# A recommender's feature crosses: additions of the pooled sums moved from VectorE to adding transfers

**Profile.** The page is one execution under the profiler, slowest core; times in us unless marked ns, Lnnn a source line. Parts: engine busy times, 40 slices in busy tenths (PEclk is TensorE's granted clock), DMA queues, the critical chain, the costliest instruction groups (busy, mean ns, idle before and its releaser), DMA issues.

```text
span 1600.2 us, 15402 instructions
## 1 busy us (share of the span) xinstructions
PE 1471.0 (92%) x4560; PEld 839.7 (52%) x4560; DVE 1428.4 (89%) x1097; ACT 485.8 (30%) x513; POOL 1013.5 (63%) x642
## 2 busy tenths in 40 slices
PE   0168999999999999999999999999999999999999
PEld 0024555565555555565555655555555655556555
DVE  0247999989999899999999899998999999998996
ACT  0012333333332333233332323333332332333232
POOL 7778888888888778685868868686786830000000
PEclk9989999999999999999999999999999999999999
DMA  3676778967777767776787676767777666775520
GB/s 96 128 160 158 187 174 200 232 138 175 168 170 167 187 169 163 170 166 152 175 188 190 145 169 164 174 162 180 173 166 178 150 162 159 184 191 143 118 59 0
DMA packets 112621, 255.68 MB, mean 160 GB/s; under 512 B 23667, under 2 KB 54108, under 8 KB 112566
## 3 DMA queue, kind: packets, MB, share of 16 engines
q1 hardware_dynamic: 92132, 249.68, 63.6%
q0 software_dynamic: 20416, 5.43, 3.8%
q10 hardware_dynamic: 18, 0.01, 0.0%
HBM read 236.40 MB, written 18.62 MB: 159 GB/s over the span
## 4 chain that ended last, share of the span: by engine, by line
PE 67%; DVE 18%; issue 8%; POOL 2%; DMA 2%; SPq 1%; ACT 0%; DVEq 0%; POOLq 0%; ACTq 0%
PE acc L762 39%; DVE prod L548 9%; PE acc L772 9%; PE acc L768 8%; PE acc L769 8%; DVE low L568 6%; POOL emb L370 2%; PE ps_m L796 2%; DMA shift_x<-x_dram 1%; DVE cur L614 1%; PE ps_m L788 1%; PE ps_m L786 1%; SPq L247 1%; DVE cur L619 1%; PE ps_m L803 0%
## 5 line engine op out<-in xcount | busy, mean ns | idle before, releaser
L370 POOL DMA_INDIRECT emb<-in_tbl,ids_now x624 | 1005.0, 1611 | 282.4 <-issue 187.2
L762 PE MATMUL acc<-prod,w_sb 128*128 128x512 f32 (+1 forms) x2056 | 941.7, 596 | 33.9 <-DVE prod L558 18.9
L548 DVE TENSOR_TENSOR prod<-tile_x,tile_h 128x1280 f32<-128x1280 f32 x512 | 739.0, 1490 | 59.9 <-PE acc L772 32.8
L485 ACT ACTIVATE high<-prod 128x1024 fp32r<-128x1024 f32 (+1 forms) x318 | 363.7, 1144 | 934.7 <-PE acc L772 673.6
L762 PEld LDWEIGHTS acc<-prod,w_sb 128*128 128x128 f32 (+1 forms) x2056 | 389.1, 190 | 406.4 <-issue 365.7
L568 DVE TENSOR_TENSOR low<-prod,high 128x1024 fp32r<-128x1024 f32 (+1 forms) x318 | 423.4, 1332 | 1.5 <-ACT high L485 1.5
L768 PE MATMUL acc<-high,w_high 128*128 128x512 f32 (+1 forms) x700 | 403.7, 577 | 0.0
L542 DVE TENSOR_TENSOR prod<-shift_x 117x1536 f32<-117x1536 f32 x127 | 256.8, 2023 | 30.6 <-PE acc L772 27.4
L769 PE MATMUL acc<-high,w_low 128*128 128x512 f32 (+1 forms) x700 | 275.7, 394 | 0.0
L772 PE MATMUL acc<-low,w_high 128*128 128x512 f32 (+1 forms) x700 | 221.7, 405 | 39.0 <-DVE low L568 38.3
L768 PEld LDWEIGHTS acc<-high,w_high 128*128 128x128 f32 (+1 forms) x700 | 132.1, 189 | 93.0 <-issue 71.5
(11 more groups left out here) (50 smaller groups left out, 208.0 us busy)
## 6 DMA issues: line engine op xcount, KB each, us to landing
tile_x<-x_dram SPq DMA_DIRECT2D x160, 512.0 KB, 9.3
shift_x<-x_dram SPq DMA_DIRECT2D x480, 156.0 KB
tile_h<-h_dram SPq DMA_DIRECT2D x128, 512.0 KB, 7.6
emb<-in_tbl,ids_now POOLq DMA_INDIRECT x624, 2.4
h_dram<-next_h SPq DMA_DIRECT2D x32, 256.0 KB, 4.9
x_dram<-emb_t SPq DMA_DIRECT2D x30, 256.0 KB, 2.5
x_dram<-emb_t SPq DMA_DIRECT2D x32, 56.0 KB, 2.1
w_sb<-in_w SPq DMA_DIRECT2D x1, 704.0 KB, 7.8
```

The costliest lines, as they stand in the source:

```text
L370: nc.gpsimd.indirect_dma_start(out=emb[:, p, f * DIM:(f + 1) * DIM], out_offset=None, in_=tables[f], in_offset=bass.IndirectOffsetOnAxis(a ...
L485: nc.scalar.activation(high[0:rows, part, 0:slab.split, :], prod[0:rows, slot, tiles, :], ACT.Copy).then_inc(high_made, 1)
L548: last = nc.vector.tensor_tensor(prod[:, slot, :, piece:piece + PIECE], tiles[:, :, cols], h[:, u:u + 1, cols].broadcast_to([PART, XT, PIE ...
L762: last = nc.tensor.matmul(acc, w, prod[0:rows, slot, c, :], start=slab.first and c == 0, stop=slab.last and not slab.split and c == many - 1)
```

**Starting point.**

| | before |
|---|---|
| time, median of 3 | 1601.9 us |
| profiled execution: time, span | 1602.04 us, 1600.2 us |
| TensorE, VectorE busy | 1471.0 us (92%), 1428.4 us (89%) |
| ScalarE, GpSimd busy | 485.8 us (30%), 1013.5 us (63%) |
| granted clock of TensorE, mean | 0.995 |
| 39 gathers a block (624): mean of one, issue to landing | 1.611 us, 2.4 us |
| mean busy share of the DMA engines by queue: hardware, software | 63.6%, 3.8% |

**Computes.**

```python
e = jnp.stack([tbl_0[ids[:, 0]], ..., tbl_38[ids[:, 38]]], axis=1)      # 2048 x 39 x 16
z0 = jnp.einsum('bid,bjd->bdij', x0, x0).reshape(B, D, F0 * F0)          # x0 = e
cur0 = jax.nn.relu(jnp.einsum('bdk,kl->bld', z0, W0))                    # 128 channels
next_h, direct0 = jnp.split(cur0, 2, axis=1)
z1 = jnp.einsum('bid,bjd->bdij', x0, next_h).reshape(B, D, F0 * Fk)
cur1 = jax.nn.relu(jnp.einsum('bdk,kl->bld', z1, W1))
z = jnp.sum(jnp.concatenate([direct0, cur1], axis=1), axis=-1)           # over the 16 dims
h = jnp.concatenate([z, dense_ctx], axis=1)
h = jnp.maximum(h @ W_top1 + b_top1, 0.0)
h = jnp.maximum(h @ W_top2 + b_top2, 0.0)
y = h @ W_top3
```

**Patch.** The first two halvings of each result become adding transfers issued by GpSimd between the gathers: for `direct` after the gathers of fields 23 and 29, for `cur1` of the block before after those of fields 20 and 26. The second of each waits for the first. VectorE keeps the two small additions of each, now after slabs 11 and 12 and after 14 and 15. ScalarE takes the odd half's relu into a buffer of its own (`cur1_odd`) and moves half of the `direct` sums into `feat_b`. The perceptron's turn moves from the even block of a pair to the odd one, the loading of its context with it.

```diff
-STEPS = Steps(relu0_odd=1, evacuate_1=None, halve_direct=5, move_dsum=8, join_direct=10, relu1=9, relu0_even=13,
+STEPS = Steps(relu0_odd=1, evacuate_1=None, sum_direct=11, sum_cur1=14, relu1=9, relu0_even=13,
               transpose=16, evacuate=18, own_shift_1=None, l1_even_end=8, next_0=8, next_0_end=12, next_1=20)
+LAST_STEPS = STEPS._replace(sum_cur1=8, sum_direct=10)
...
+STAGES = 2
+CUR1_AT, DIRECT_AT = [20, 26], [23, 29]
...
         @block.gpsimd
...
+            def add_direct(b, stage):
+                if stage == 0:
+                    pool.wait_ge(cur0_ready, 2 * b + 2)
+                    pool.dma_start(direct[0:HALF, :], direct[HALF:, :], accum_op=ALU.add).then_inc(direct_sums, 16)
+                else:
+                    pool.wait_ge(direct_sums, SUM_SEM * b + 16)
+                    pool.dma_start(direct[0:HALF, 0:512], direct[0:HALF, 512:1024],
+                                   accum_op=ALU.add).then_inc(direct_sums, 16)
+
+            def add_cur1(b, stage):
+                if stage == 0:
+                    pool.wait_ge(cur1_both, b + 1)
+                    pool.dma_start(cur1_odd[:, :], cur1[:, :], accum_op=ALU.add).then_inc(cur1_sums, 16)
+                else:
+                    pool.wait_ge(cur1_sums, SUM_SEM * b + 16)
+                    pool.dma_start(cur1_odd[:, 0:512], cur1_odd[:, 512:1024],
+                                   accum_op=ALU.add).then_inc(cur1_sums, 16)
+
+            def sums(b, f):
+                if b >= 1 and f in CUR1_AT:
+                    add_cur1(b - 1, CUR1_AT.index(f))
+                if f in DIRECT_AT:
+                    add_direct(b, DIRECT_AT.index(f))
+
+            def gather_and_sum(p, b, rows_in):
+                for f in rest:
+                    gather(p, [f], lambda f: rows_in)
+                    sums(b, f)
...
-                gather(1, rest, lambda f: gathered[1])
+                gather_and_sum(1, 2 * g - 2, gathered[1])
...
-                    gather(0, rest, lambda f: gathered[0])
+                    gather_and_sum(0, 2 * g - 1, gathered[0])
+            for b in range(BLOCKS - 3, BLOCKS):
+                for f in rest:
+                    sums(b, f)
...
+            def relu1_odd(b, end):
+                act.wait_ge(used, end)
+                if not fixed(b, 0):
+                    act.wait_ge(feat_a_ready, b)
+                nc.scalar.activation(cur1_odd[:, :], acc1[:, :], ACT.Relu).then_inc(cur1_both, 1)
...
-            def halve_direct(b):
-                dve.wait_ge(cur0_ready, 2 * b + 2)
-                nc.vector.tensor_tensor(direct[:, 0:512], direct[:, 0:512], direct[:, 512:1024],
-                                        ALU.add).then_inc(direct_half, 1)
-
             def quarter_direct(b):
-                dve.wait_ge(direct_half, b + 1)
-                nc.vector.tensor_tensor(direct[:, 0:256], direct[:, 0:256], direct[:, 256:512],
+                dve.wait_ge(direct_sums, SUM_SEM * (b + 1))
+                nc.vector.tensor_tensor(direct[0:HALF, 0:256], direct[0:HALF, 0:256], direct[0:HALF, 256:512],
                                         ALU.add).then_inc(direct_quarter, 1)
...
-            def add_odd(b, end):
-                dve.wait_ge(used, end)
-                dve.wait_ge(cur1_even, b + 1)
-                nc.vector.scalar_tensor_tensor(cur1[:, :], acc1[:, :], 0.0, cur1[:, :],
-                                               ALU.max, ALU.add).then_inc(cur1_both, 1)
...
-                        if i == 12:
-                            mlp3(turn, cols)
+                        if i == 9:
+                            mlp3(turn, slice(0, PAIR))
...
             with pe.Fori(1, PAIRS - 1) as g:
-                body(2 * g, g - 1, blocks=2 * g, more_x=g + 1)
-                body(2 * g + 1, more_x=g + 2, odd=True)
+                body(2 * g, more_x=g + 1)
+                body(2 * g + 1, g - 1, blocks=2 * g, more_x=g + 2, odd=True)
```

More of the change, by code:

```diff
@@ L67 @@
 SLOTS, HIGHS, LAG = 4, 2, 2
-Steps = namedtuple("Steps", "relu0_odd evacuate_1 halve_direct move_dsum join_direct relu1 relu0_even transpose evacuate "
+Steps = namedtuple("Steps", "relu0_odd evacuate_1 sum_direct sum_cur1 relu1 relu0_even transpose evacuate "
                    "own_shift_1 l1_even_end next_0 next_0_end next_1")
-STEPS = Steps(relu0_odd=1, evacuate_1=None, halve_direct=5, move_dsum=8, join_direct=10, relu1=9, relu0_even=13,
+STEPS = Steps(relu0_odd=1, evacuate_1=None, sum_direct=11, sum_cur1=14, relu1=9, relu0_even=13,
               transpose=16, evacuate=18, own_shift_1=None, l1_even_end=8, next_0=8, next_0_end=12, next_1=20)
-FIRST_STEPS = Steps(relu0_odd=9, evacuate_1=10, halve_direct=13, move_dsum=17, join_direct=20, relu1=12, relu0_even=21,
+LAST_STEPS = STEPS._replace(sum_cur1=8, sum_direct=10)
+FIRST_STEPS = Steps(relu0_odd=9, evacuate_1=10, sum_direct=19, sum_cur1=None, relu1=12, relu0_even=21,
                     transpose=25, evacuate=27, own_shift_1=4, l1_even_end=12, next_0=16, next_0_end=20, next_1=24)
+STAGES = 2
+CUR1_AT, DIRECT_AT = [20, 26], [23, 29]
 def splits(slabs):
@@ L130, in cin_kernel @@
         cur1 = sb("cur1", [PART, COLS])
-        dsum = sb("dsum", [PART, PART])
+        cur1_odd = sb("cur1_odd", [PART, COLS])
         w0_sb = sb("w0_sb", [K0, len(PAIRS0), CH])
@@ L148, in cin_kernel @@
         small = sb("small", [PART, PAIR])
-        dsum_odd = small[0:HALF, 0:PART]
+        dsum = small[0:HALF, 0:PART]
         y_now = small[HALF:HALF + 1, :]
@@ L196, in cin_kernel @@
         cur1_both = sem("cur1_both")
-        cur1_half = sem("cur1_half")
-        cur1_quarter = sem("cur1_quarter")
-        direct_half = sem("direct_half")
+        direct_sums = sem("direct_sums")
+        cur1_sums = sem("cur1_sums")
         direct_quarter = sem("direct_quarter")
         direct_summed = sem("direct_summed")
-        dsum_odd_ready = sem("dsum_odd_ready")
-        feat_b_ready = sem("feat_b_ready")
+        cur1_quarter = sem("cur1_quarter")
         feat_a_ready = sem("feat_a_ready")
+        dsum_moved = sem("dsum_moved")
+        last_feat_a = sem("last_feat_a")
         context_in = sem("context_in")
@@ L219, in cin_kernel @@
         GATH_SEM = 16 * FIELDS
+        SUM_SEM = 16 * STAGES
         PAIRS = BLOCKS // 2
@@ L234, in steps_of @@
         def steps_of(b):
-            return FIRST_STEPS if fixed(b, 0) else STEPS
+            return FIRST_STEPS if fixed(b, 0) else LAST_STEPS if fixed(b, BLOCKS - 1) else STEPS
         block = ctx.enter_context(nc.Block())
@@ L338, in body @@
                     load_h(1)
+                if more_h:
+                    sp.wait_ge(made, x_free_0)
+                    load_x(x_next, 0)
                 if context is not None:
@@ L356, in body @@
                     load_x(x_next, 1)
-            body(0, context=(0, 0))
-            body(1)
+            body(0)
+            body(1, context=(0, 0))
             with sp.Fori(1, PAIRS - 1) as g:
[L361 to L364, removed]
+                at = sp.snap(g * PAIR)
+                body(2 * g)
+                body(2 * g + 1, context=(g, at))
+            body(BLOCKS - 2, more_x=False)
+            body(BLOCKS - 1, more_x=False, more_h=False, context=(PAIRS - 1, BATCH - PAIR))
         @block.gpsimd
@@ L431, in relu1 @@
                 if not fixed(b, 0):
+                    act.wait_ge(cur1_sums, SUM_SEM * (b - 1) + 16)
+                nc.scalar.activation(cur1[:, :], acc1[:, :], ACT.Relu).then_inc(cur1_even, 1)
+            def relu1_odd(b, end):
+                act.wait_ge(used, end)
+                if not fixed(b, 0):
                     act.wait_ge(feat_a_ready, b)
-                nc.scalar.activation(cur1[:, :], acc1[:, :], ACT.Relu).then_inc(cur1_even, 1)
+                nc.scalar.activation(cur1_odd[:, :], acc1[:, :], ACT.Relu).then_inc(cur1_both, 1)
             def evacuate_first():
@@ L448, in evacuate, with move_dsum @@
                                      ACT.Copy).then_inc(emb_t_ready, 1)
+            def move_dsum(pair):
+                act.wait_ge(direct_summed, 2 * pair + 1)
+                if not fixed(pair, 0):
+                    act.wait_ge(m1_done, pair)
+                nc.scalar.activation(feat_b[0:HALF, 0:PART], dsum, ACT.Copy).then_inc(dsum_moved, 1)
             def hidden1(turn, cols):
@@ L490, in _, with body @@
             act.wait_ge(weights_in, 16 * 8)
-            def body(b, more_x=True, more_h=True, turn=None, cols=slice(0, PAIR), at=None):
+            def body(b, more_x=True, more_h=True, turn=None, at=None, pair=None):
                 slabs, steps = slabs_of(b), steps_of(b)
@@ L497, in body @@
                         round_high(slabs, i, slab_at(b, 0), split_at(b))
+                    if i == 0 and not first:
+                        relu1_odd(b - 1, slab_at(b, -N0))
                     if i == steps.relu0_odd:
                         relu0(b, 1, slab_at(b, 8 if first else 0), first)
-                    if i == 6 and turn is not None:
```

(109 more changed lines are left out.)

5 lines of the change are left out of this document (removed).

**Estimate beforehand.** It took the loop from gathers over VectorE's sum to the transposes as the bound, about 103 us a block; some 9 us for each of twelve blocks, +108 us less a few, gave 1705 us, between 1640 and 1765.

**Outcome.** Run time went up by 16.2%.

The changed kernel takes 1861.86 us (median; 1853.48 to 1866.43) beside 1600.85 us of the kernel before: 1.162 times as long, interval 1.158 to 1.167. It was forecast slower, at 1705 us between 1640 and 1765; the direction holds, the size does not.

The account below looks back on a forecast made before the run.

Parts of the forecast that it names:

- Lighter work on VectorE can win about 15 us: Steady blocks, TensorE and VectorE nearly level: taking work from VectorE alone can win about 1 us a block, some 15 us.
- The relu on ScalarE and the perceptron's move cost nothing: The odd columns' relu lies in ScalarE's idle time; the perceptron's matmuls only move to a pair's other block.
- The sums come too late for VectorE, and the loop closes over the transposes: From GpSimd's gathers to VectorE's sum after slab 11 and back over TensorE's transposes: about 74 + 29 = 103 us a block.
- Some 9 us more for each of twelve blocks, 108 us in all: The twelve blocks whose sums stand between gathers: some 9 us each, +108 us, less a few in the last blocks.
- The gathers: GpSimd's queue: first gather 14.60 us, field 29's about 67 us after the start; issues and landing make some 74 us.
- The loop itself: Transposes to sum and back: about 103 us a block, against 95.8 between gather starts and about 93 in a pair's mean.
- The start: First blocks: no term of their own, only the some 9 us for each of the twelve blocks.
- VectorE stops for its sum: After slab 11 VectorE, waiting in order, stops for the `direct` sum; TensorE runs dry, delaying transposes and the next gathers.
- The other way out: Rival: lighter VectorE shrinks the first gather from 14.60 to 2 us, sums land in time: 1587 us; faster had 0.14.

**Why the forecast had the direction and missed the size.**

The change made the kernel 261 us slower (1600.85 to 1861.86 us) by two causes, which the runs took apart. First, VectorE waits for sums that stand behind the gathers in GpSimd's queue, 299.8 us in 13 blocks. Second, VectorE's new small additions of `direct` on 64 partitions are followed by a gather that GpSimd can't finish until VectorE next pauses: it is held for 38.7 to 44.5 us in twelve blocks. Either the late issue or the 64 partitions removed leaves most of the loss, both removed leave 21 us of it:

| | sums issued late (after fields 23, 29) | sums issued early (after fields 8, 14) |
|---|---|---|
| small additions of `direct` on 64 partitions | 1861.86 us (the change) | 1770.46 us |
| the same on 128 partitions | 1802.8 us | 1622.85 us |

They don't add: 180 us for the late sums alone, 148 us for the 64 partitions alone, 239 us together. The hold also makes early sums late: with the sums issued early VectorE waits 207.3 us for them on 64 partitions and 46.7 us on 128. The likely reason why the two don't add, argued and not tested by itself, is that a queue full with a held gather and an order that makes VectorE wait fill the same time. The closest pair differs in the partitions alone: with the sums early and written to the same buffer, the kernel took 1780.54 us on 64 partitions and 1622.85 us on 128.

Point by point:

- *Lighter work on VectorE can win about 15 us.* Right, and shown: with both causes removed, a steady block takes 91.0 us for 93.05 us before, and the last eleven intervals between blocks together are 16.4 us shorter (1004.4 for 1020.8 us). TensorE, busy 180.97 of 182.00 us in two such blocks, bounds it.
- *The relu on ScalarE and the perceptron's move cost nothing.* The run with both causes removed keeps relu, move and all four adding transfers, and ends at 1622.85 us; its excess lies in the first three intervals, which are 38.0 us longer than before, and not in the steady blocks. So they cost nothing there that shows.
- *The sums come too late for VectorE, and the loop closes over the transposes.* Right in kind. With the additions on 128 partitions, where no gather is held longer than before, the loop takes 106.0 us a block; forecast were 103 us. Three parts of it, as the changed kernel shows them, were near: issues of 0.94 to 1.04 us between the gathers for 1 us, 4.4 us from issue to landing for 3 us, 29.8 us from VectorE's going on to the copy of the transposed rows (878.72 to 908.54) for 29 us, where the forecast had read 31 us off the rows.
- *Some 9 us more for each of twelve blocks, 108 us in all.* This step failed, in three terms of its sum.
  - The gathers: the sum took them as long as they had been, the longest 14.60 us. In the changed kernel one of a block is held for some 44 us, GpSimd never waits for the transposes, and the block is 111.3 us in ten steady blocks for 93.05 us, 18 us longer and not 9.
  - The loop itself: without that hold it is 106.0 us, 13 us longer. Some 9 us came of setting 103 us beside 95.8 us, the longer block of a pair, as well as beside the mean of 93 us, which alone gives 10.
  - The start: the sum treated the first blocks like the others, but the first three intervals add 82 us (319.7 for 237.5 us), and still 73 us with the additions on 128 partitions (310.8 us). VectorE's longest waits, 43.36 and 27.23 us, lie there, where the gathers are behind from the start: in the kernel before, GpSimd's first wait for the transposes ends at 567 us.

  So the spans differ by 264 us: 82 us in the first three intervals, 182 us in the ten steady ones, 4 us in the last, less 4 us at the ends. By the runs, 1861.86 us is 157 us above the forecast; 98 us of that are there without the hold (1802.8 us with the additions on 128 partitions), and 59 us come with it.
- *VectorE stops for its sum.* It does, but it is not the only one to stop, and the forecast named no other: ScalarE's first relu of `cur1` in a block now waits for the first adding transfer of `cur1`, 176.3 us in 12 waits, and TensorE waits 72.8 us for ScalarE. In the block whose long gather starts at 879.42 us ScalarE went on at 867.83 and VectorE at 878.72, so there VectorE's wait is the one that ended last. What ScalarE's wait costs by itself no run shows.
- *The other way out: the first gather of a block shrinks if VectorE is lighter, and the time ends at 1587 us.* The time did not come, though a part of this did. In the changed kernel GpSimd doesn't idle ahead of a block's first gather, and that one isn't held; another is, behind the addition on 64 partitions. With both causes removed the first gather takes 1.06 to 1.80 us where GpSimd had waited for the transposes, but in six blocks a later one is held for 23.9 to 31.7 us.

Two simpler explanations fell as well. That issuing the sums earlier would be enough was refuted by 1770.46 us, and that the adding transfers hold the gathers was refuted by the run without them: 1720.95 us with gathers held 32 to 40 us and VectorE waiting for no sum.

TensorE's granted clock fell with its idle times: 1.00 in the blocks before, 0.89 to 0.92 in blocks of the changed kernel, and its busy time grew from 1471.0 to 1500.9 us. That follows the stalls, as it is back at 1.00 in the steady blocks with both causes removed.

**What to carry to other kernels.**

Before work moves into a queue that something else fills, ask when its place in that queue comes up, and whether the consumer's wait delays what feeds the queue: then it is a loop, and the loop's length is the block's. An engine that looks idle enough on the average (GpSimd, 63%) may have no slack where the new work needs it; and a share measured before says little if the change alters the pauses of the engine that it works beside. In a kernel like this one, where gathers run beside VectorE, give VectorE's short additions all 128 partitions, or put them just ahead of a pause, as the join of the kernel before was. And look into the odd one of a trace before the kernel is changed: the longest gather of the kernel before, 23.93 us, stood behind that join in the one block in which VectorE did not pause soon after it, and was a sign of what came in twelve blocks of the changed kernel.

**What the runs showed of the hardware.**

A gather of GpSimd that is held ends 0.8 to 0.9 us after VectorE pauses: 923.30 after 922.48 in the changed kernel, 858.14 after about 857.3 in the kernel before. Of the 104 gathers of over 6 us in all runs 95 end so; at the end of the other nine the trace shows no pause of over 0.02 us. A pause of 0.94 us frees the gather, in one block one of 0.05 us, and the gathers behind it go on at 1.1 to 2.2 us beside a VectorE that works without a break. Two things were seen to bring the hold about. One is a start of GpSimd, after an idle time, beside a busy VectorE (10.57 us of idle time, then 14.60 us for the gather). It is not so each time: with both causes removed, gathers after 1.75 to 2.70 us of idle time took 1.06 to 1.80 us, and with the additions on 128 partitions and the sums late, one after 21.17 us took 1.59 us. The other, not expected, is a VectorE instruction on 64 partitions: where VectorE did not pause sooner, the gather behind a 64x128 or 64x256 addition took 32 to 44 us, while that behind a 128x128 addition of the same length took 1.03 us. The kernel before shows it too: the gather behind its 64x128 join took 23.93, 2.70 or 1.03 us, as VectorE paused 23.18, 1.95 or 0.29 us behind the start of the join. While it lasts, VectorE's instructions are a hair shorter, 5.68 for 5.69 us.

The Trainium skill, page "SBUF — State Buffer", section "Who interferes with whom", says that a VectorE instruction with two SBUF inputs contends with a GpSimd instruction that reads SBUF. The Trainium skill, same page, section "Summary: rules for kernel authors", says that in this case the second one to issue is blocked until the first has finished. The traces agree that the two get in each other's way, as a gather reads its ids from SBUF and VectorE's products read two tiles there; but the gather of 43.88 us was held over some thirty VectorE instructions, not over one, and here the measurement decides.

The Trainium skill, page "DMA: Bandwidth & Descriptors", section "SWDGE vs HWDGE vs iDMA", says that a transfer that accumulates can be issued from GpSimd only; all adding transfers of these runs were issued there, in one queue with the gathers, and no run tries another engine.

Why 64 partitions make the difference is open; no run tried other numbers than 64, 117 and 128, or a 64-partition instruction on the upper half.
